# A fixed on-chip memory map for the first attention and the gated feed-forward, with feed-forward work placed in the attention's last slots

## The diff under test

All tiles of the first three phases get fixed addresses in one map, and all phases share one allocation of the eight PSUM banks, so that tiles of the gated feed-forward can be filled while the first attention still runs, in addresses that it no longer uses. In slots 104 to 138 of the first attention the first 6 of the 21 weight parts are loaded and made, coeff is computed there (slots 108 to 120; the pieces of its sums come at a denser spacing and all before slot 106), the input of feed-forward batch 0 is loaded, and its first two column tiles of the up products (4 PSUM banks) are computed in slots 130 to 137. The output projection, normalisation, transposes and stores of the attention's last batch leave the attention phase and are interleaved with batch 0 of the feed-forward phase. There the remaining 15 parts are loaded and made; the differences of parts 6 to 8 are taken by GpSimd, before its dequantisation. The second attention and the quantised feed-forward keep their order of work. The diff, cut to its core:

```diff
+EARLY = 6
...
+def part_at(s, begin, every):
+
+    i, r = divmod(s - begin, every)
+    return i if 0 <= i < EARLY and r == 0 else None
+
+
+def up_chunk_at(s):
+
+    return s - 130 if 130 <= s < 138 else None
+
+
+def raw_part(w, i):
+
+    g, n = i // 3, i % 3
+    if n == 2:
+        return w[:, g * GT:(g + 1) * GT, :]
+    return w[:, :, g * GT * P:(g + 1) * GT * P]
...
-        PIECES = [(32 * b + 6 + 3 * c // 2, BESIDE * b + c) for b in range(B) for c in range(BESIDE)] if sums_of else []
+        PIECES = [(5 + 6 * i // 5, i) for i in range(B * BESIDE)] if pairs else []
...
+            def load_part(i):
+                for s in range(2):
+                    sp.dma_start(m.raws[i // 3][i % 3][s][:, :, :],
+                                 raw_part(pairs[i % 3][s], i)).then_inc(part_in[i], 16)
...
+                if pairs and s == 104:
+                    sp.wait_ge(qk_done, GROUPS_QK * B)
+                    for i in range(3):
+                        load_part(i)
+                if pairs and s == 109:
+                    sp.wait_ge(v_done, TT * B)
+                    for i in range(3, EARLY):
+                        load_part(i)
...
+            last = B - 1 if pairs else B
+            if pairs:
+                for t in range(TT):
+                    sp.wait_ge(res_in[t], 16 * B)
+                sp.wait_ge(next_x_in, 32)
+            else:
+                for t in range(TT):
+                    store_row(TT * (B - 1) + t)
+                for t in range(TT):
+                    store_tile(TT * (B - 1) + t)
...
+                if pairs and s == 110:
+                    for t in range(TT):
+                        pool.wait_ge(hi_stored[t], 16)
+                    for i in range(2):
+                        pool.wait_ge(lo_stored[i], 32)
+                    pool.wait_ge(v_done, TT * B)
+                    for half, dst in zip(xt_out, (x_hi, x_lo)):
+                        pool.dma_start(dst[:, :, :], half[0]).then_inc(next_x_in, 16)
+                i = early(s, 112)
+                if i is not None:
+                    pool.wait_ge(part_in[i], 32)
+                    pool.tensor_tensor(raw(i, 0), raw(i, 0), raw(i, 1), ALU.subtract).then_inc(raw_diff, 1)
...
+                i = early(s, 113)
+                if i is not None:
+                    act.wait_ge(raw_diff, i + 1)
+                    act.activation(raw(i, 0), raw(i, 0), ACT.Sign).then_inc(sign_done, 1)
+                i = early(s, 122, 3)
+                if i is not None:
+                    act.wait_ge(w_made, i + 1)
+                    act.activation(split(i, 0), m.made[:, i % 2, :], ACT.Copy).then_inc(hi_made, 1)
+
+            if not pairs:
+                for t in range(TT):
+                    copy_tile(TT * (B - 1) + t)
...
+                if pairs and s == 108:
+                    dve.wait_ge(abs_done, B * BESIDE)
+                    dve.tensor_reduce(total[:, :], sums[:, :, :], AX.X, ALU.add).then_inc(sum_done, 1)
+                if pairs and s == 120:
+                    dve.wait_ge(total_done, 1)
+                    dve.tensor_scalar(m.coeff[:, :], pj[:, 0:3], 1.0 / (C * F), None, ALU.mult).then_inc(coeff_done, 1)
+                i = early(s, 121, 3)
+                if i is not None:
+                    if i == 0:
+                        dve.wait_ge(coeff_done, 1)
+                        dve.wait_ge(plane_l, GROUPS_QK * B)
+                    if i >= 2:
+                        dve.wait_ge(lo_made, i - 1)
+                    dve.wait_ge(sign_done, i + 1)
+                    dve.scalar_tensor_tensor(out=m.made[:, i % 2, :], in0=raw(i, 0), scalar=m.coeff[:, i % 3:i % 3 + 1],
+                                             in1=raw(i, 1), op0=ALU.mult, op1=ALU.add).then_inc(w_made, 1)
+                i = early(s, 123, 3)
+                if i is not None:
+                    dve.wait_ge(hi_made, i + 1)
+                    dve.tensor_tensor(split(i, 1), m.made[:, i % 2, :], split(i, 0).bitcast(F32), ALU.subtract).then_inc(lo_made, 1)
...
+            def up_chunk(c):
+                f, n, half = c // 4, c // 2 % 2, c % 2
+                for k in (2 * half, 2 * half + 1):
+                    cols = slice(f * P, (f + 1) * P)
+                    product3(pe, m.bank(4 + 2 * f + n), (m.parts[0][n][0][:, k, cols], m.parts[0][n][1][:, k, cols]),
+                             x(k, every), k == 0, k == KT - 1)
...
+                if pairs and s == 119:
+                    pe.wait_ge(ones_row, 1)
+                    pe.wait_ge(sum_done, 1)
+                    pe.wait_ge(o_read, TT * (B - 1))
+                    pe.matmul(pj[:, 0:3], ones[:, :], total[:, :], start=True, stop=True).then_inc(total_done, 1)
+                c = up_chunk_at(s) if pairs else None
+                if c is not None:
+                    if c == 0:
+                        pe.wait_ge(next_x_in, 32)
+                        pe.wait_ge(s_read, 3 * NH)
+                    if c % 4 == 0:
+                        pe.wait_ge(lo_made, 2)
+                    if c == 4:
+                        pe.wait_ge(max_neg, NQUADS)
+                    if c == 6:
+                        pe.wait_ge(tile_done, TT * (B - 1))
+                    up_chunk(c)
...
-            sp.dma_start(y[:, 1, 0:B * BESIDE], sums_in).then_inc(sums_set, 16)
...
+            def load_group(g):
+                for i in range(3 * g, 3 * g + 3):
+                    for s in range(2):
+                        sp.dma_start(m.raws[g][i % 3][s][:, :, :],
+                                     raw_part(pairs[i % 3][s], i)).then_inc(raw_in[g], 16)
+
+            load_group(2)
+            load_group(3)
+            load_group(4)
+            sp.wait_ge(last_o, TT)
+            load_group(5)
+            for t in range(TT):
+                sp.wait_ge(last_normed, t + 1)
+                sp.dma_start(x_in[B - 1, t * P:(t + 1) * P, :], y[:, t, :]).then_inc(last_rows[t], 16)
...
+            for t in range(TT):
+                sp.wait_ge(last_stored[t], 32)
+            sp.wait_ge(w_done, 15 - EARLY)
+            load_group(6)
...
+            def difference(i):
+                pool.wait_ge(raw_in[i // 3], 96)
+                pool.tensor_tensor(raw(i, 0), raw(i, 0), raw(i, 1), ALU.subtract).then_inc(diff_done, 1)
+
...
-                    pool.wait_ge(up_done, 2 * FT * (b + 1))
+                    if first(b):
+                        for t in range(TT):
+                            pool.wait_ge(last_stored[t], 32)
+                    pool.wait_ge(up_done, 2 * FT * (b + 1) - HAD)
                     hold(pool, held)
                     load(following)
 
-            load(0)
+            difference(EARLY)
+            last_rows_root()
+            difference(EARLY + 1)
+            difference(EARLY + 2)
...
+            for i in range(EARLY, EARLY + 3):
+                if i == EARLY:
+                    silu(0, 0)
+                    high_half(0, 0)
+                    silu(0, 1)
+                    high_half(0, 1)
+                sign(i)
+            for i in range(EARLY, EARLY + 3):
+                high(i)
+            for f in range(2, FT):
+                silu(0, f)
+                if f in (3, 4):
+                    last_tile_hi(2 * (f - 3))
+                    last_tile_hi(2 * (f - 3) + 1)
+                high_half(0, f)
+                g = f // 2 + 2
+                if g < GROUPS:
+                    if f % 2 == 0:
+                        for i in range(3 * g, 3 * g + 3):
+                            sign(i)
+                        high(3 * g)
+                    else:
+                        high(3 * g + 1)
+                        high(3 * g + 2)
...
-            dve.memset(y[:, 0, 0:P], 1.0).then_inc(ones_set, 1)
-            dve.wait_ge(sums_set, 16)
-            dve.tensor_reduce(total[:, :], sums, AX.X, ALU.add).then_inc(sum_done, 1)
...
+            product(0, 0)
+            low_half(0, 0)
+            product(0, 1)
+            low_half(0, 1)
+            st = Steps(dve, last_steps, 0, 2 * TT)
+            for t in range(TT):
+                last_add(t)
+            for t in range(TT):
+                dve.wait_ge(last_read, t + 1)
+                st.inc(dve.bn_stats(stats[:, t, :], y[:, t, :]))
+            st.wait()
+            for t in range(TT):
+                st.inc(dve.bn_aggr(mv[:, t, :], stats[:, t, :]))
+            st.wait()
+            st.end()
+            dve.tensor_scalar(small[:, 0, :], mv[:, :, 1], EPS, None, ALU.add).then_inc(last_asked, 1)
+            make(EARLY)
+            dve.wait_ge(last_rooted, 1)
+            for t in range(TT):
+                dve.tensor_scalar(y[:, t, :], y[:, t, :], mv[:, t, 0:1], small[:, 3, t:t + 1],
+                                  ALU.subtract, ALU.mult).then_inc(last_normed, 1)
+            low(EARLY)
+            make(EARLY + 1)
+            make(EARLY + 2)
+            low(EARLY + 1)
+            low(EARLY + 2)
+            for f in range(2, FT):
+                product(0, f)
```

(179 more changed lines are left out.)

357 lines of the change are left out of this document (160 added, 197 removed).

## The program it belongs to

```
def _binary_diff_weight(w, base):
    d = w - base
    coeff = jnp.mean(jnp.abs(d))
    return base + coeff * jnp.sign(d)
...
    W1, W2, W3 = (_binary_diff_weight(w, mean_w) ...)      # 1792x512, 512x1792, 1792x512
    gate = jnp.einsum('bsh,ih->bsi', hidden_states, W1)
    up = jnp.einsum('bsh,ih->bsi', hidden_states, W3)
    h = jax.nn.silu(gate) * up
    return jnp.einsum('bsi,hi->bsh', h, W2)
...
    x = L0_attn_x
    x = _layernorm(x + _L0_attn_ref(x, wq, wk, wv, wo))    # 32 heads of 16, causal, rotary
    x = _layernorm(x + _L0_ffn_ref(x, w1, mean_w1, w2, mean_w2, w3, mean_w3))
    x = _layernorm(x + _L1_attn_ref(x, wq, wk, wv, wo))
    x = _layernorm(x + _L1_ffn_ref(x, w_idx, absmax, bias))  # w = NF4_CODE[w_idx] * absmax
```

## Baseline

| what | value |
|---|---|
| median of 3 runs | 1851.5 us (1849.44 to 1852.25) |
| profiled execution, its own time | 1847.46 us |
| span of the profiled execution | 1845.8 us |
| TensorE matmul busy | 1559.8 us, 85% of the span |
| VectorE busy | 983.0 us, 53% |
| ScalarE busy | 710.5 us, 38% |
| GpSimd busy | 883.7 us, 48% |
| memory read and written | 155.17 MB and 69.25 MB |

### Its profile

The page is one execution under the profiler, slowest core; times in us unless marked ns, Lnnn a source line. Parts: engine busy times, 40 slices in busy tenths (PEclk is TensorE's granted clock), DMA queues, the critical chain, the costliest instruction groups (busy, mean ns, idle before and its releaser), DMA issues. The chain is left out here.

```text
span 1845.8 us, 26974 instructions
## 1 busy us (share of the span) xinstructions
PE 1559.8 (85%) x9634; PEld 1057.1 (57%) x9634; DVE 983.0 (53%) x1777; ACT 710.5 (38%) x1018; POOL 883.7 (48%) x1340
## 2 busy tenths in 40 slices
PE   5789999999977289999999996467999999998754
PEld 4445555555543168878788785343555555565444
DVE  6656567576563399311311313365666766757316
ACT  3346546556543155211211211133653654644200
POOL 5246446446322488568686877331541632521132
PEclk9899999999998599999999998678999999999877
DMA  5454645645642890220401301533333353453175
GB/s 199 119 125 137 154 111 153 182 116 155 173 116 76 286 317 12 92 80 7 148 6 57 97 12 51 208 110 94 87 100 112 112 145 91 127 133 111 45 279 182
DMA packets 166471, 226.80 MB, mean 123 GB/s; under 512 B 17744, under 2 KB 127696, under 8 KB 161872
## 3 DMA queue, kind: packets, MB, share of 16 engines
q1 hardware_dynamic: 154480, 188.81, 35.7%
q0 software_dynamic: 6304, 31.46, 4.9%
q10 hardware_dynamic: 5568, 4.98, 0.8%
HBM read 155.17 MB, written 69.25 MB: 122 GB/s over the span
## 5 line engine op out<-in xcount | busy, mean ns | idle before, releaser
L600 ACT ACTIVATE a_pt<-a_ps 128x1280 f32<-128x1280 f32 x256 | 316.5, 1236 | 244.6 <-PE a_ps L983 242.5
L721 DVE TENSOR_REDUCE a_fm<-a_ps 128x1 f32<-128x512 f32 (+1 forms) x512 | 278.1, 550 | 136.3 <-PE a_ps L940 136.3
L934 PE MATMUL a_ps<-a_ks,a_qs 96*128 96x512 bf16 (+3 forms) x1024 | 255.9, 307 | 32.0 <-DVE a_fm L721 18.2
L977 PE MATMUL a_ps<-a_qs,a_ks 99*128 99x512 bf16 (+3 forms) x1024 | 233.1, 306 | 28.2 <-ACT a_pt L600 19.2
L721 DVE TENSOR_REDUCE a_bm<-a_ps 128x4 f32<-128x512 f32 x256 | 176.2, 688 | 123.3 <-PE a_ps L940 121.5
L977 PEld LDWEIGHTS a_ps<-a_qs,a_ks 99*128 99x128 bf16 x1024 | 91.4, 99 | 204.3 <-issue 88.9
L74 PE MATMUL f_ps<-f_x_hi,f_w_hi 128*128 128x512 f32 x448 | 178.0, 397 | 31.3 <-DVE f_w_lo L1308 21.7
L1005 PE MATMUL a_pv<-a_pt,a_vaug 128*17 128x512 f32 (+3 forms) x2048 | 181.1, 449 | 15.0 <-ACT a_pt L600 13.5
L1211 POOL TENSOR_SCALAR f_code<-f_idx 128x128 f32<-128x128 int32 x240 | 181.2, 755 | 17.4
L75 PE MATMUL f_ps<-f_x_lo,f_w_hi 128*128 128x512 f32 x448 | 176.3, 394 | 0.0
L76 PE MATMUL f_ps<-f_x_hi,f_w_lo 128*128 128x512 f32 x448 | 176.1, 393 | 0.0
(11 more groups left out here) (191 smaller groups left out, 3256.4 us busy)
## 6 DMA issues: line engine op xcount, KB each, us to landing
a_qs<-q_planes SPq DMA_DIRECT2D x64, 192.0 KB
a_ks<-k_planes SPq DMA_DIRECT2D x64, 192.0 KB
a_wpiece<-in_w SPq DMA_DIRECT2D x84, 128.0 KB, 2.6
a_wpiece<-in_mean_w SPq DMA_DIRECT2D x84, 128.0 KB, 4.8
f_w_diff<-in_w SPq DMA_DIRECT2D x21, 512.0 KB, 9.2
f_w_base<-in_mean_w SPq DMA_DIRECT2D x21, 512.0 KB, 9.2
q_planes<-a_pl SPq DMA_DIRECT2D x24, 384.0 KB, 2.6
k_planes<-a_pl SPq DMA_DIRECT2D x24, 384.0 KB, 4.8
```

The source lines that it names most:

```text
L600: act.activation(pt[:, G % PTR, :], ps[1][:, 0:SC], ACT.Exp, scale=float(D) ** -0.5).then_inc(exp_done, 1)
L721: dve.tensor_reduce(out, ps[0][:, c0:c0 + n * k].rearrange("p (a k) -> p a k", k=k), AX.X, ALU.max).then_inc(s_read, 1)
L934: return pe.matmul(ps[0][:, S_AT[i]:S_AT[i] + P * (i + 1)], qs[0:ROWS, q % RING, c0 + i * P:c0 + (i + 1) * P], ks[0:ROWS, q % RING, c0:c0 ...
L977: return pe.matmul(ps[1][:, ST_AT[j]:ST_AT[j] + T - P * j], ks[0:rows, q % RING, c0 + j * P:c0 + (j + 1) * P], qs[0:rows, q % RING, c0 + P ...
```

## Measured

Run time stayed within half a per cent, up by 0.46%.

The changed kernel takes 1860.5 us (median of 20 runs, 1850.8 to 1866.7), the kernel before 1851.2 us (20 runs); the ratio is 1.0046 with a 95% interval of 1.0031 to 1.0061. It is slower by half a per cent, where about 1825 us was forecast. The execution that the profile shows took 1851.55 us and is among the quickest of the 20; its span is 3.8 us over that of before, so the trace shows the parts of the change fully, but only part of the 9 us between the medians.

A forecast was written before the change was run, and what follows sets the result against it. TensorE, nearly idle for 44 us at the phase boundary, sets the end; alone it would start batch 1 37 us sooner, but GpSimd's pieces leave 26. Likeliest 1851.5 - 27, about 1825 us, range 1807 to 1841.

The forecast's parts named there:

- That the attention would end as early as before, plus 3 us for the parts made in its slots: First attention: it should end near 594 us, plus some 3 us for 6 parts made in its slots.
- The early parts in the slots: 3 us: First attention's slots: making 6 feed-forward parts there should add some 3 us before the feed-forward starts TensorE.
- an exchange: Phase boundary on TensorE: output projection, about 11 us, moves in; two column tiles, about 11 us, are done earlier.
- The first output product near 597 us, 3 us after the attention's end: Phase boundary: the feed-forward starts TensorE near 597 us with the output projection, instead of its first feed-forward product at 639.9.
- GpSimd's dequantisation takes part of the gain: Feed-forward batch 0: GpSimd's pieces end near 735 us, load lands 8 us later; batch 1 26 us sooner, not 37.
- The other side, 1865 us, through a delayed loop of maxima and exponentials: Attention's slots: making 6 parts on ScalarE and VectorE costs 29 us if all exposed, against 16 gained; slower has chance 0.05.

## Looking back

### Why the prediction was wrong

The main cause of the measured outcome is the spacing of small background loads. The sums of |w - base| for the coefficient are made in 84 pieces beside the attention's heads; SyncE's queue loads a piece, GpSimd takes its difference and ScalarE its absolute sum. These sums had to be ready by slot 108, so the change put the pieces at five of every six slots instead of two of three, with the same two buffers. That alone makes the kernel before 27.5 us slower (1878.5 against 1851.0 us). With the former spacing, for the 63 pieces that fit and without the other 21, the changed kernel takes 1820.5 us. So the rest of the change gains some 30 us, and the spacing, which the prediction didn't price, loses more than that: 40 us between the medians of 1820.5 and 1860.5, 33 between the spans of the two profiled executions.

- *That the attention would end as early as before, plus 3 us for the parts made in its slots.* This is the step that failed. The exponential of the last head came 38.1 us late. 28.0 us of that were lost by head 96 of 128, before any part was loaded, and the spacing of the pieces accounts for them: with the former spacing head 96 was within 0.2 us of the kernel before. The diff showed the new spacing and the text ahead of the prediction told of it, but the sum held no term for it. Engine busy times made it look harmless: a piece is 0.7 us of GpSimd and 0.6 us of ScalarE, and both were under 60% busy in the stretch. The price was in the waits for the load: GpSimd already waited 46.7 us for pieces in the kernel before, a sign that the two buffers had little slack. With 83 pieces in the slots where there were 65 the wait became 86.4 us.
- *The early parts in the slots: 3 us.* No run shows this term by itself. With the former spacing for 63 pieces the stretch from head 96 to the last head takes 118.5 us, in the changed kernel 123.7, each with 6.7 to 6.8 us of products of the early column tiles, which the prediction counted as an exchange. Against the kernel before with the dense spacing alone, which has hardly a piece in this stretch either (111.3 us), and less these products, that leaves an estimated 0.5 and 5.7 us: the size forecast, at least roughly.
- *The first output product near 597 us, 3 us after the attention's end.* With the former spacing it starts at 597.04 us.
- *GpSimd's dequantisation takes part of the gain: its third piece ends near 735 us, batch 1 starts near 743 us.* With the former spacing the load of batch 1 is sent at 734.8 us, behind that piece, and batch 1 starts at 743.5 us; TensorE stands for 10.5 us for this load in that kernel and in the changed one. The mechanism and its size were right. Its steps give 26 us, where the likeliest time takes 27. The time of 1825 us is near that of a kernel with the pieces left at their spacing (1820.5 us with a quarter of them left out).
- *The other side, 1865 us, through a delayed loop of maxima and exponentials.* The measured 1860.5 us lies near it by luck. The loop was indeed delayed, but 28.0 us of the delay came in slots before any part was made, from the pieces and not from the making of parts, which was named.
- *The new addresses or PSUM banks,* a rival that the prediction didn't weigh, are not the cause. The second attention has both and took 481.4 us where it took 480.2, from first to last exponential; and the loss up to head 96 appears in full (32.0 us) in a kernel with neither.

How a late load reached TensorE: ScalarE works in order, and the absolute sum of a piece stands in its list ahead of the next slot's copies and exponential; in one slot of the changed kernel it began an exponential at 115.60 us whose scores were done at 113.0, right behind the sum of a late piece. While GpSimd waited for the load, ScalarE waited for GpSimd (71.1 us to head 96, 53.4 before), and TensorE for ScalarE: 21 us more than before. TensorE's idle time to head 96 rose by 20.1 us, and its products took 7.9 us longer at a mean granted clock of 0.95 against 0.99; together the 28 us. Taking away only the loads and keeping the work of all 84 pieces gave 1819.2 us, so it is not the work. A third buffer, in the kernel before with the dense spacing, took the time from 1878.5 to 1849.0 us at a higher memory traffic (149 against 138 GB/s to head 96), though 8.6 of the 32.0 us by which head 96 was late stayed; so it is in the main not the traffic either, but the time between a buffer's release and the need for its next piece. That time holds the wait in the queue and the landing: in the slot just named the load went out 4.1 us after its buffer was free, behind six loads of queries and keys, and GpSimd had the piece some 8 us later.

The Trainium skill, "Trainium Kernel Development and Optimization", section Best Practices, advises to double-buffer so that loads overlap with compute. Here, at the dense spacing, two buffers didn't hide the loads and three did (1878.5 and 1849.0 us). The Trainium skill, "DMA: Bandwidth & Descriptors", section "Anatomy of one DMA — SWDGE (gpsimd) path", fits a load as about 2.0 us plus its bytes at 436 GB/s for loads issued from GpSimd, which would be an estimated 2.3 us for half a piece of 128 KB. The loads here are issued by another queue, SyncE's; from issue to landing they took 2.0 us at best, 2.8 in the median and 9.7 at worst. It is the slow ones that the buffers must cover.

What stays open: the trace of the changed kernel accounts for 3.8 of the 9 us between the medians; the rest lies in executions of which there is no trace. Nor is it known why the spacing costs 40 us between medians in the changed kernel and 27.5 in the kernel before, where the profiled executions differ by about 33 us in both. That a third buffer would also mend the changed kernel itself is likely from these runs, but was not tried; nor was a load of batch 1 ahead of GpSimd's third piece, which would aim at the 10.5 us.

### What to carry to other kernels

When a diff moves background work to other slots, price its spacing by the waits it already has, not by its busy time: a ring of buffers whose consumer already waits for loads has little slack, and a further wait can land on whatever stands behind that consumer in its engine's order. Compare the same step of the loop (here the exponential of head n) in both traces first; the place where the difference begins to grow pointed to the cause here, where the spans of the two traces differed by only 3.8 us. And give a prefetch ring depth for the worst landing time, 9.7 us here, not for the median of 2.8; that rule is drawn from two depths, two and three, in one kernel.

### What the runs showed that was not expected

Of the 28 us lost to head 96, some 8 were the clock: TensorE's busy time was 361.6 us for products that took 353.7 before, and in the one wait followed closely TensorE stood from 113.75 to 116.87 us and the granted clock was at 1.2 GHz from 115.0 to 121.8. And more traffic went with less time: with three buffers memory traffic was 149 GB/s to head 96, against 140 in the kernel before and 138 with two buffers, in a kernel that did the same work 23 us sooner than with two.
